# One program block in place of two in a two-layer network: joined stages, an unrolled last network, and a projection in one orientation

**Profile.** The page is one execution under the profiler, slowest core; times in us unless marked ns, Lnnn a source line. Parts: engine busy times, 40 slices in busy tenths (PEclk is TensorE's granted clock), DMA queues, the critical chain, the costliest instruction groups (busy, mean ns, idle before and its releaser), DMA issues.

```text
span 446.8 us, 10983 instructions
## 1 busy us (share of the span) xinstructions
PE 401.6 (90%) x3715; PEld 306.5 (69%) x3715; DVE 243.2 (54%) x1045; ACT 179.7 (40%) x550; POOL 146.9 (33%) x348
## 2 busy tenths in 40 slices
PE   5987999999998866999999999999799999997895
PEld 2544565565654446999999988777567787776684
DVE  2275868868777422222224637775247776765243
ACT  1336666666654412222234423110235545552164
POOL 1356787776766320000002051020023334333120
PEclk9799999999998998999999999999889999997599
DMA  8420000000451004445443220000000000000012
GB/s 284 156 75 12 8 13 10 9 14 7 120 184 48 20 3 142 142 116 163 147 142 118 97 72 1 0 2 1 0 1 0 3 1 1 4 0 1 0 36 60
DMA packets 18887, 24.74 MB, mean 55 GB/s; under 512 B 3058, under 2 KB 10386, under 8 KB 18706
## 3 DMA queue, kind: packets, MB, share of 16 engines
q1 hardware_dynamic: 17682, 22.88, 16.3%
q10 hardware_dynamic: 1152, 1.18, 0.8%
HBM read 23.01 MB, written 1.05 MB: 54 GB/s over the span
## 4 chain that ended last, share of the span: by engine, by line
PE 33%; issue 11%; POOL 6%; DMA 5%; DVE 3%; SPq 2%; ACT 1%; ACTq 0%; POOLq 0%; DVEq 0%
PE ps L577 9%; PE ps L643 6%; DMA ewo<-in_ewo 5%; PE ps L584 4%; PE ps L1234 3%; POOL rs L996 3%; POOL qk L989 2%; PE ps L628 2%; PE ps L1227 1%; PE ps L1011 1%; PE ps L1026 1%; SPq L542 1%; PE ps L1243 1%; PE ps L607 1%; PE ps L637 1%
## 5 line engine op out<-in xcount | busy, mean ns | idle before, releaser
L409 DVE CUSTOM_DVE_ANT_0 nsh<-causal,ps 128x128 f32<-128x128 f32 x256 | 55.8, 284 | 9.5 <-PE ps L226 8.1
L777 DVE TENSOR_TENSOR hid<-gel,ps 128x512 f32<-128x512 f32 x32 | 22.0, 687 | 63.6 <-ACT gel L706 63.6
L342 ACT ACTIVATE pth<-ps 128x512 f32<-128x512 f32 x64 | 34.8, 595 | 27.9 <-PE ps L231 27.9
L183 POOL TENSOR_SCALAR_AFFINE_SELECT pth<-pth 128x512 f32<-128x512 f32 x64 | 39.3, 639 | 19.0 <-ACT pth L342 18.9
L706 ACT ACTIVATE gel<-ps 128x512 f32<-128x512 f32 x32 | 19.1, 597 | 65.2 <-PE ps L577 65.2
L226 PE MATMUL ps<-kbd,qkr 32*128 32x512 f32 x128 | 37.0, 652 | 5.9 <-DVE nmh L409 5.9
L577 PE MATMUL ps<-xx,ewi 128*128 128x128 f32 x256 | 33.6, 287 | 5.9 <-DMA ewo<-in_ewo 5.9
L989 POOL TENSOR_TENSOR qk<-rtm 128x256 f32<-128x256 f32 x16 | 11.6, 727 | 76.3 <-DVE rtm L1155 76.3
L577 PEld LDWEIGHTS ps<-xx,ewi 128*128 128x128 f32 x256 | 31.4, 200 | 7.2 <-DMA ewo<-in_ewo 7.0
L231 PE MATMUL ps<-qbd,qkr 32*128 32x512 f32 x128 | 35.3, 628 | 0.0
L643 PE MATMUL ps<-we,sc 128*128 128x128 f32 x256 | 32.8, 281 | 0.0
(11 more groups left out here) (188 smaller groups left out, 885.0 us busy)
## 6 DMA issues: line engine op xcount, KB each, us to landing
ewi<-in_ewi SPq DMA_DIRECT2D x32, 256.0 KB, 2.9
ewo<-in_ewo SPq DMA_DIRECT2D x16, 256.0 KB, 3.6
mk<-in_masks SPq DMA_DIRECT2D x16, 64.5 KB, 1.9
vs<-in_v SPq DMA_DIRECT2D x16, 64.0 KB, 1.8
xx<-in_x SPq DMA_DIRECT2D x1, 1024.0 KB, 12.0
out_dram<-fin SPq DMA_DIRECT2D x8, 128.0 KB, 1.8
xx<-in_xt SPq DMA_DIRECT2D x1, 768.0 KB, 8.4
kt<-in_kt SPq DMA_DIRECT2D x1, 768.0 KB, 10.0
```

Source lines behind the costliest of these rows:

```text
L183: pool.affine_select(part, part, pattern=[[0, HQ], [1, P]], compare_op=ALU.is_ge, fill=0.0, base=0, channel_multiplier=-1).then_inc(a_se, 1)
L342: act.activation(pth[:, m % 2, HQ * g:HQ * (g + 1), :], bank[5 + g % 2].rearrange("p (j q) -> p j q", j=HQ), ACT.Exp, scale=-1.0).then_inc ...
L409: ins = dve.tensor_tensor_reduce(nsh[:, g % 2, j, :], causal[:, :], bank[3 + g % 2][:, j * P:(j + 1) * P], 1.0, -3 * NEG, ALU.add, ALU.min ...
L777: dve.tensor_tensor(hid[:, t % 2, w, :], gel[:, w, :], bank[2 * w + 1], ALU.mult).then_inc(b_hid[w], 1)
```

**Starting point.**

| | us |
|---|---|
| median of 3 runs (lowest, highest) | 448.7 (448.05, 453.22) |
| profiled execution, its own time | 448.46 |
| profiled execution, span of the instructions | 446.8 |
| TensorE matmuls busy | 401.6 (90%) |
| VectorE busy | 243.2 (54%) |
| ScalarE busy | 179.7 (40%) |
| GpSimd busy | 146.9 (33%) |

**Reference program.**

```python
# layer 0
q = x + embed[stage][..., None]                       # attention over a side input
y = softmax(q @ side.T) @ side                        # (first softmax of a sample)
x = x + attn16(y, Wq, Wk, Wv) @ Wo.T                  # 16 heads of 8, rotary, causal
h = w0 * ffn(x, Wi0[e], Wi1[e], Wo[e]) + w1 * ffn(x, sWi0, sWi1, sWo)   # "gated network"
# ffn(x, a, b, c) = (gelu(x @ a) * (x @ b)) @ c ;  w0, w1 from a small gate on row 0
x = x + mixture_of_8_experts_top2(h)                  # "mixture"
# layer 1
p = masked_pooling(x)                                 # "pooling"
x = x + (rmsnorm(retention(p)) * silu(p @ Wg)) @ Wo1  # "retention"
z = x @ weight[subject].T + bias[subject]             # "last network": select,
x = x + fp16(fp8(relu(z @ w1.T + b1)) @ fp8(w2.T) + fp16(b2))   # widen, narrow
```

**Patch.**

- The two blocks become one; `layer0` has the attention and the gated network, `layer1` the rest. Buffers of the later stages that share memory with the attention's are placed in a second scratch space.
- TensorE's list for the last four samples of the attention is written out and alternates with the first steps of the gated network. The last two score tiles of two samples use banks 3 and 4, and the gated network's banks are renumbered through `room`. ScalarE and VectorE lists are joined in the same way.
- The expert weights of samples 0 and 1 are issued before the other weights of the later stages, and without a wait for the attention's end.
- The projection is computed in the turned orientation alone (plane 1). `x` is no longer loaded in plane 0; in the gated network TensorE turns each sample back, and ScalarE copies it to plane 0.
- In the last network the loops are written out, the first four pairs' selects and widens alternate with the drain of the retention, four buffers replace two for `hq` and `fin`, and GpSimd gathers the weights of pairs 0 and 1 before the retention starts and the others after it.

```diff
 # sync
-            xx[:, 0] <- D["x"]                       (one load of 1 MB at t == 1)
+        expert(0)
+        expert(1)
         for group in ("mixture", "pooling", "retention", "quantized"):
             load.start(sp, group)
         mask_loads(sp)
+        for t in range(2, B):
+            expert(t)
 # tensor, attention: projection of sample u
-                pe.matmul(bank[1][:, 0:P], aot[:, :], wo[:, :], start=True, stop=True)
-                pe.matmul(bank[1][:, P:2 * P], wo[:, :], aot[:, :], start=True, stop=True).then_inc(a_ow, 1)
+            pe.matmul(bank[1][:, 0:P], wo[:, :], aot[:, :], start=True, stop=True).then_inc(a_ow, 1)
 # vector, attention: its addition
-                dve.tensor_tensor(both, bank[1][:, 0:2 * P].rearrange("p (a n) -> p a n", a=2), both, ALU.add)
+            dve.tensor_tensor(xx[:, 1, u, :], bank[1][:, 0:P], xx[:, 1, u, :], ALU.add).then_inc(a_x, 1)
 # tensor, end of the attention (was: the same loop run to t = B + 4, then the end of the block)
+        turn_maxima(B - 2)
+        values(B - 4)
+        result(B - 5)
+        sums(B - 4)
+        turn_maxima(B - 1)
+        bounds(B - 2, 2)
+        bounds(B - 2, 0)
+        turned(B - 2, 2)
+        ...
+        bounds(B - 1, 0)
+        turned(B - 1, 0)
+        turned(B - 1, 1)
+        up(0, 0, ewi[:, 0])
+        result(B - 3)
+        values(B - 2)
+        sums(B - 2)
+        pe.wait_ge(a_he, 4 * B)
+        up(0, 1, load["swi"])
+        down(0, 0, ewo[:, 0])
+        result(B - 2)
+        values(B - 1)
+        sums(B - 1)
+        up(1, 0, ewi[:, 1])
+        turn_input(0)
+        down(0, 1, load["swo"])
+        result(B - 1)
 # tensor, gated network: per sample
+        def turn_input(t):
+            pe.transpose(room[4 + t % 2][:, 2 * P:3 * P], xx[:, 1, t, :], ident[:, :])
 # scalar, gated network: per sample
             act.activation(est[:, :, o, :], room[4 + o % 2][:, 0:2 * P].rearrange("p (w s) -> p w s", w=2), ACT.Copy)
+            act.activation(xx[:, 0, o, :], room[4 + o % 2][:, 2 * P:3 * P], ACT.Copy).then_inc(b_est, 1)
 # gpsimd, layer 1 (was: all pairs in the last network, two buffers ahead)
+        selected(0)
+        selected(1)
         for t in range(2, B + 3):
             ...
+        for g in range(2, PAIRS):
+            selected(g)
 # tensor, end of layer 1 (was: the retention's loop to t = B + 3, a wait for its last result,
 # then steps() over the pairs: select(g), widen(g - 1), narrow(g - 2))
+        select(0)
+        retained(LAST)
+        select(1)
+        turn_retained(LAST - 1)
+        widen(0)
+        project_back(LAST - 1)
+        select(2)
+        widen(1)
+        turn_result(LAST - 1)
+        turn_retained(LAST)
+        select(3)
+        widen(2)
+        project_back(LAST)
+        select(4)
+        widen(3)
+        turn_result(LAST)
+        narrow(0)
+        for g in range(1, PAIRS):
+            if g + 4 < PAIRS:
+                select(g + 4)
+            if g + 3 < PAIRS:
+                widen(g + 3)
+            narrow(g)
```

More of the change, by code:

```diff
@@ L71, in live, with layer0 @@
     return not isinstance(t, int) or 0 <= t - lag < count
-def layer0_attention(nc, D, on, mask_loads):
+def layer0(nc, D, on, mask_loads):
     sb, sem, bank, xx, ident, idx, load = on.sb, on.sem, on.bank, on.xx, on.ident, on.idx, on.load
+    GROUPS = ((0, 8), (8, B))
+    SPLIT = GROUPS[0][1]
+    PARTS = 3
+    be = load["be"]
+    identb = sb("identb", [P, P], BF16)
+    ewi = sb("ewi", [P, 2, 2, FF])
+    ewo = sb("ewo", [P, 2, FC, P])
+    gel = sb("gel", [P, 2, FF])
+    hid = sb("hid", [P, 2, 2, FF])
+    est = sb("est", [P, 2, B, P])
+    hgate = sb("hgate", [P, B])
+    lg = sb("lg", [P, 2, B])
+    mg = sb("mg", [P, B])
+    dg = sb("dg", [P, 2, B])
+    eg = sb("eg", [P, 2, B])
+    sg = sb("sg", [P, B])
+    rg = sb("rg", [P, B])
+    wg = sb("wgt", [P, 2, B])
+    bep = sb("bep", [P, PARTS, P], BF16)
+    res1 = sb("res1", [P, P])
+    ones = sb("ones", [P, P], BF16)
+    L = sb("L", [P, B, NE])
+    m1 = sb("m1", [P, B])
+    m2 = sb("m2", [P, B])
+    k1 = sb("k1", [P, B])
+    k2 = sb("k2", [P, B])
+    dd = sb("dd", [P, B])
+    e2 = sb("e2", [P, B])
+    den = sb("den", [P, B])
+    r1 = sb("r1", [P, B])
+    r2 = sb("r2", [P, B])
+    gs = sb("gs", [P, B, NE])
+    gsp = sb("gsp", [P, B, 4, NE], BF16)
+    space = on.scratch()
+    sb = space.sb
     emb = sb("emb", [P, 6, P])
@@ L212, in _, with scale_shared, apart_by_expert @@
                 apart_queries(t)
+        pool.memset(ones[:, :], 1.0).then_inc(b_ones, 1)
+        pool.memset(gsp[:, :, :, :], 0.0).then_inc(b_ones, 1)
+        load.wait(pool, "mixture")
+        def scale_shared(g):
+            pool.wait_ge(b_w, g + 1)
+            for b in range(*GROUPS[g], g + 1):
+                pool.tensor_scalar(est[:, 1, b, :], est[:, 1, b, :], wg[:, 1, b:b + 1], 1.0, ALU.mult, ALU.mult).then_inc(b_sh, 1)
+        def apart_by_expert(i):
+            pool.wait_ge(c_gt, i + 1)
+            for e in range(NE):
+                ins = pool.tensor_scalar(gbd[:, i, e, :], gst[:, i, :], load["own8"][:, e:e + 1], 1.0, ALU.mult, ALU.mult)
+            ins.then_inc(c_bd, 1)
+        scale_shared(0)
+        apart_by_expert(0)
+        apart_by_expert(1)
+        scale_shared(1)
+        apart_by_expert(3)
     @block.tensor
@@ L323, in _, with up, down @@
                 bounds(e, 2)
+        def up(t, w, wi):
+            ge(pe, a_x, t + 1)
+            if w == 0:
+                pe.wait_ge(s_ew[t % 2], 48 * (t // 2 + 1))
+            ge(pe, b_hid[w], t)
+            for j in range(2):
+                for c in range(FC):
+                    ins = pe.matmul(room[2 * w + j][:, c * P:(c + 1) * P], wi[:, j, c * P:(c + 1) * P],
+                                    xx[:, 1, t, :], start=True, stop=True)
+            ins.then_inc(b_up[w], 1)
+        def down(t, w, w_out):
+            ge(pe, b_hid[w], t + 1)
+            for c in range(FC):
+                ins = pe.matmul(room[4 + t % 2][:, w * P:(w + 1) * P], w_out[:, c, :], hid[:, t % 2, w, c * P:(c + 1) * P],
+                                start=(c == 0), stop=(c == FC - 1))
+            ins.then_inc(b_dn[w], 1)
@@ new lines, in turn_input, with gate_hidden, gate_logits @@
+        def turn_input(t):
+            pe.transpose(room[4 + t % 2][:, 2 * P:3 * P], xx[:, 1, t, :], ident[:, :])
+        def gate_hidden(g):
+            lo, hi = GROUPS[g]
+            to = small(g)[0][:, 0:hi - lo]
+            pe.wait_ge(b_est, hi)
+            pe.matmul(to, load["g0"][:, 0, :], est[:, 0, lo:hi, 0], start=True, stop=False)
+            pe.matmul(to, load["g0"][:, 1, :], est[:, 1, lo:hi, 0], start=False, stop=True).then_inc(b_g, 1)
+        def gate_logits(g):
+            lo, hi = GROUPS[g]
+            pe.wait_ge(b_relu, g + 1)
+            for w in range(2):
+                ins = pe.matmul(small(g)[0][:, P + w * B:P + w * B + hi - lo], load["g1"][:, w, :], hgate[:, lo:hi],
+                                start=True, stop=True)
+            ins.then_inc(b_l, 1)
@@ new lines, in logits, with turn_weights @@
+        def logits(g, half):
+            lo = GROUPS[g][0]
+            for b in range(lo + 4 * half, lo + 4 * half + 4):
+                pe.wait_ge(b_c, b + 1)
+                ins = pe.matmul(small(g)[1][:, (b - lo) * NE:(b - lo + 1) * NE], c2t[:, b, :], load["wgate"][:, :],
+                                start=True, stop=True)
+            ins.then_inc(b_logits, 1)
+        def turn_weights(g):
+            pe.wait_ge(b_ones, 2)
+            pe.wait_ge(c_part, PARTS * (g + 1))
+            for i in range(2):
+                four = gsp[:, 8 * g + 4 * i:8 * g + 4 * i + 4, :, :].rearrange("p b q e -> p (b q e)")
+                ins = pe.transpose(small(g)[1][:, P + 64 * i:P + 64 * (i + 1)].bitcast(BF16), four, identb[:, :])
+            ins.then_inc(c_tp, 1)
@@ new lines, in spread_weights, with experts @@
+        def spread_weights(t):
+            r = slice(32 * (t % 4), 32 * (t % 4) + 32)
+            if t // 4 == 2:
+                pe.wait_ge(c_bd2, 1)
+            else:
+                ge(pe, c_bd, (1, 2, 2, 3)[t // 4])
+            ge(pe, c_sc, 2 * (t - 1))
+            for j in range(2):
+                ins = pe.matmul(spread(t)[j], ones[r, :], gbd[r, t // 4, 4 * j:4 * j + 4, :], start=True, stop=True)
+            ins.then_inc(c_gb, 1)
+        def experts(t):
+            r = slice(32 * (t % 4), 32 * (t % 4) + 32)
+            to = room[t % 2][:, 0:P]
+            ge(pe, c_xs, t - 1)
+            ge(pe, c_xt, t - 1)
+            for q in range(PARTS):
+                pe.matmul(to, gst[r, t // 4, :], bep[r, q, :], start=(q == 0), stop=False)
+            if t == 1:
+                gate_logits(1)
+            for e in range(NE):
+                if e % 4 == 0:
+                    pe.wait_ge(c_sc, 2 * t + e // 4 + 1)
+                ins = pe.matmul(to, sc[:, t % 2, e, :], load["we"][:, e * P:(e + 1) * P], start=False, stop=(e == NE - 1))
```

(271 more changed lines are left out.)

585 lines of the change are left out of this document (203 added, 382 removed).

**After the run.** The kernel now needs 6.3% less time.

| | before | after |
|---|---|---|
| median, us (lowest, highest) | 449.32 (448.05, 453.22) | 421.3 (420.21, 423.68) |
| ratio to before, 95% interval | | 0.937 [0.9299, 0.9441] |
| span of the profiled execution, us | 446.8 | 419.2 |
| mean granted TensorE clock | 0.961 | 0.977 |
| TensorE matmuls busy, us | 401.6 | 387.3 |

What follows compares the result with a forecast made beforehand. TensorE was taken to bound the kernel nearly everywhere; 448.7 - 8.5 (handover) - 2.8 (projection) + 3.0 (turning) - 8.8 (end) = 431.6 us, and with less input to load 431 us, 424 to 438 us 8 times in 10.

Steps and rivals of the forecast that it cites:

- The handover: Attention to gated network, 150 to 180 us: gated steps fill gaps, expert weights arrive early; 8.5 of 10.0 us gained.
- The end: Retention's drain and last network: 9.8 us of idle time and reduced clock to gain, 8.8 us after GpSimd's gathers.
- GpSimd's late gathers: At the end: pairs from 2 on gathered only after the last normalisation, expected to hold TensorE about 1 us.
- The projection: Attention's steady cycle: second projection holds the next matmul back 0.23 us; twelve samples give 2.8 us gained.
- The turning: Gated network, TensorE full: turning back adds one block per sample, 16 x 0.19 = 3.0 us lost.
- The way to no gain: Fixed order: TensorE waits for last samples' softmax and GpSimd's late gathers; joins give 3 us each, turning takes 3: about 443 us.
- a smaller load at the start: Start of the kernel: less input to load takes the forecast from 431.6 to 431 us.

**Why the prediction was right in direction and wrong in size.**

The kernel went from 449.3 to 421.3 us (ratio 0.937, interval 0.9299 to 0.9441), and the forecast was 431 us, 424 to 438. The main cause of the gain is the handover from the attention to the gated network, 16.2 us of the 27.6 us by which the spans differ; the new end gives 8.6 us, the single projection 2.5 us.

**The handover: the step that failed.** The prediction added TensorE's idle time from 150 to 180 us (8.8 us) and 1.2 us for the reduced clock, and counted 8.5 of these 10.0 us as gained, because gated work fills the gaps and the expert weights are there early. The handover, from the turning of sample 13's score maxima to the first gated product of sample 3, gave 16.2 us. What failed: it gave the gaps of the last samples to gated work alone, had no term for the new order of these samples with its four score banks, and took all busy time beyond the 1.2 us as work that stays.

The causal scores of a sample are four tiles. In the kernel before they are computed in two pairs, because only two PSUM banks (the buffers that TensorE writes its results to) hold them. TensorE's rows of the kernel before:

```profile
148.53 1.03 PE L231 MATMUL ps<-qbd,qkr 32*128 32x512 f32 x4
150.72 0.39 PE L237 MATMUL ps<-nmbd,minus 32*128 32x512 bf16 x2 [1.16 <-ACT pth L342]
150.95 1.02 PE L231 MATMUL ps<-qbd,qkr 32*128 32x512 f32 x4
```

Two tiles took 1.03 us, and with two more banks for the last two samples four took 1.03 us. A sample's scores so held TensorE for about 3.6 us, 1.2 us of it a wait for the exponentials of the first pair, and after the change for 1.2 to 1.3 us. With two banks put back alone in the changed kernel, the handover was 6.3 us longer, 4.7 us without a spell of reduced clock, and the ratio to the kernel before 0.9592 instead of 0.937. The Trainium skill, "TensorEngine Tiling (Array Packing)", sections "Key Properties" and "Gotcha 1: PSUM Pressure", says that tiles run independently and that different row tiles write to different PSUM banks and cannot access the same bank at once; the traces agree, with four tiles in 1.03 us in four banks and two in 1.03 us in two, and no run here puts two tiles into one bank. The Trainium skill, "Perfetto Trace Analysis", section "Identifying the Most-Contended Engine", says that the matmul busy share is not a good measure of how close a kernel is to its limit, because matmuls are pipelined. That reason no run here shows, but the traces agree that busy is not full: the same four tiles kept TensorE busy for 2.4 us in pairs and for 1.2 to 1.3 us at once.

The whole of the 16.2 us, undone one part after the other (another sequence could divide it a little otherwise), with the spells of reduced clock around 142 us set apart:

- early expert weights and no common wait: 5.9 us (with them put back late, TensorE waited 3.3 us for weights, and the next 32 records took 5.3 us instead of 3.6);
- the old order of the last samples with its two banks: 3.8 us, which the 4.7 us of the two banks alone are enough to account for;
- gated steps between the attention's: 3.3 us;
- second projections of the last five samples: 1.1 us, which the prediction left uncounted as part of the handover;
- a spell of reduced clock in the kernel before: 1.6 us;
- shorter waits, above all for the weights of sample 2: 0.6 us.

The first and the third are what the prediction named, 9.1 us together where it had 8.5; for the rest, 7.1 us, it had no term. (About 2.3 us of the idle time that it counted were the two waits between pairs of score tiles, which the four banks removed, not gated work.) No part alone is the cause: with the early weights but the old order of the last samples the kernel took 430.9 us, with the gated steps merely moved behind 424.7 us.

In TensorE's time the 16.2 us are 8.8 us less idle and 7.4 us less busy (38.6 to 31.2 us). That the idle part equals the 8.8 us of the prediction is chance: the whole handover had 12.1 us of idle time, and 3.3 us are left. Of the busy part, about 3.0 us are reduced clock (3.65 us from 142.57 to 146.22, at a granted clock of 0.54, for instructions that took 2.25 us at 1.00 after the change; and 5.22 us behind the wait for weights, at 0.69, instead of 3.6 us), about 2.4 us the pairs of score tiles, and 1.1 us the second projections. Why the clock fell at 142 us, behind waits of only 1.2 and 0.2 us, is open.

**The end: right in size, in part by luck.** The prediction gave the drain of the retention and the last network 8.8 us, and it measured 8.6 us; alone, on top of the kernel before, this change took 439.98 us against 449.65 us. Its split was less right, and the errors cancel: it had 4.8 us of idle time, late gathers deducted, and 4.0 us of clock. 2.9 us came from idle time, and 5.7 us from busy time, most of it because the matmuls ran at a clock of 0.97 instead of 0.82 (an estimate from the busy times and these means: 30.64 x 0.18 - 24.98 x 0.03 = 4.8 us). GpSimd's late gathers, counted at 1 us, held TensorE for 0.63 us.

**The projection: right.** 0.23 us for each of twelve samples, 2.8 us, was forecast. The cycle of a sample fell from 8.2 to 8.0 us, and after eleven such cycles TensorE was 2.5 us ahead; the others lie in the handover.

**The turning: too dear by 2 us.** The prediction put 3.0 us on it, 0.19 us a sample, with TensorE full in the gated network. It took the length of a row of two blocks, 0.38 us, where for the projection it had taken the distance to the next row. By that distance the same trace had 0.22 us for two blocks, which makes 1.8 us for sixteen:

```profile
395.04 0.38 PE L1036 MATMUL ps<-ident,cg 128*128 128x128 f32 x2
395.26 0.60 PE L1040 MATMUL ps<-wvg,zs 128*128 128x256 f32 x2
```

After the change one transpose holds TensorE back by 0.10 to 0.11 us, and with all sixteen left out the kernel's ratio was 0.94 instead of 0.937, and the handover and the gated network's middle together were 0.75 us shorter. The rest falls into waits, which grew when the transposes were gone (0.71 us at one expert product that does not wait with them).

**The way to no gain** was that the fixed order makes TensorE wait for the last samples with gated work behind them, and for GpSimd's late gathers. The first did not come about: in the 34.4 us of the handover TensorE waited for an exponential once, for 1.21 us, as it does in the kernel before, and its longest wait, 1.50 us, is for the gated network's own intermediate result, made from a product that TensorE had just computed:

```profile
160.89 1.95 PE L458 MATMUL ps<-xx,swi 128*128 128x128 f32 x16
164.34 2.02 PE L458 MATMUL ps<-xx,swi 128*128 128x128 f32 x16 [1.50 <-DVE hid L833]
```

The terms that were off add up: 7.7 us more in the handover, 3.3 us more in the gated network (0.3 us gained for 3.0 us lost), 0.3 us less from the projection and 0.2 us less at the end make 10.5 us; against that the prediction rounded 0.6 us down for a smaller load at the start, which gave nothing that can be seen.

**What to carry to other kernels.**

Where a pipeline drains into the next stage, the idle time of the tensor engine understates what a rewritten drain can give: look also for work that runs in too few tiles or at a reduced clock because the drain leaves too little of it at once. Busy time is not work that stays. In a drain, buffers of the steady state that have become free, here two score banks, can shorten the last samples' own chain. An extra step on a full engine is priced by the distance from its start to its follower's, not by the length of its row, and it costs only what is left after the waits that it displaces, so compare it with the waits of the same cycle first.

**What the runs showed of the hardware.**

Four matmul tiles of 32 rows and 512 columns in float32, in four banks, took 1.03 us, the same as two in two banks. Behind waits of 2.9 and 3.3 us for weights, TensorE's granted clock was 0.69 and 0.68, and the next sixteen records took 3.4 and 2.5 us instead of 1.8 us from start to start. Spells of reduced clock also come in one kernel and not in another with the same TensorE list up to there: the same instructions around 141 us took 4.62 us, at a granted clock of 0.63, with the expert weights issued early, and 2.99 us, at 1.00, with them issued late. The kernel before has such a spell too, alone and with the new end. A 128 x 128 transpose in float32 in a stream of matmuls held its follower back by 0.10 to 0.11 us.
